# Block 2's depthwise convolution with the weighed pixels stationary and the bump tables moving

## The edit

The operands of block 2's convolution change places. The weighed pixels are now the stationary operand: a tile holds four image rows (64 pixels) for two bump indices, 128 partitions, so each image needs four row groups times two. The bump tables are the moving operand, cut to the output rows that a group of input rows can reach (13, 9, 13 and 9 rows of 16 pixels; the first product of an image takes all 16 rows, to write the whole region). The result comes out with channels on the partitions, so the copy and the transposes back are gone, and VectorE adds it to xs from PSUM. For the first three quads of images the stationary tile has 128 columns: 96 channels of one image and 32 channels of the quad's fourth, so that four images take three products; ScalarE then gathers the fourth image from three pieces (pick_fourth). The last quad's images go one by one. v2 is written twice side by side, so that its transposes give both copies of the pixels. The tables of the bumps shrink from 4 x 24 x 16 to 2 x 17 x 16 elements a partition and are made in place. The order of the pieces is new on every engine, the tables BANK and FREE with it, and there are ten uses of blank products instead of four (13 blank products in place of 7).

```diff
+PQ = 3
+NH = NPT // 2
+GROUPS = ((1, 0, 13), (0, 0, 9), (2, 3, 16), (3, 7, 16))
...
-        v2 = [sb(f"v2{i}", [C, N]) for i in range(2)]
-        xw = [sb(f"xw{i}", [128, NPT, 2, NP, C]) for i in range(2)]
-        y_pix = [sb(f"y_pix{i}", [128, 2, NP, C]) for i in range(2)]
+        v2 = [sb(f"v2{i}", [C, NP, 4, 2, 64]) for i in range(2)]
+        xw = [sb(f"xw{i}", [128, 4, 4, NH, 128]) for i in range(2)]
+        late = sb("late", [C, PIX])
...
             def transpose_v2(p):
                 pe.wait_ge(s["v2_done"], p + 1)
-                freed(pe, "v2", p)
-                for ci in range(2):
-                    for i in range(NP):
-                        at, o = i * PIX + ci * HALF, (ci * NP + i) * C
-                        last = nc.tensor.transpose(own("v2", p)[:, o:o + C], v2[p % 2][:, at:at + HALF],
+                for i in range(NP):
+                    freed(pe, "v2", 2 * p + i)
+                    for g in range(4):
+                        last = nc.tensor.transpose(own("v2", 2 * p + i)[:, g * C:(g + 1) * C], v2[p % 2][:, i, g, :, :].rearrange("p a b -> p (a b)"),
                                                    w("ident", 0, C)[:, 0:C])
                 last.then_inc(s["v2_back"], 1)
 
-            def convolve(p, co):
-                if co == 0:
-                    if p == 0:
+            def convolve(q, k):
+                if k % 2 == 0:
+                    if q == 0 and k == 0:
                         pe.wait_ge(s["bumps_done"], 1)
-                    freed(pe, "conv", p)
-                for j, (n, ci) in enumerate([(n, ci) for n in range(NPT) for ci in range(2)]):
-                    if co == 0 and j in (0, NPT):
-                        pe.wait_ge(s["xw_done"], 2 * p + 1 + j // NPT)
-                    r = P8 * (1 + co - ci)
-                    last = mm(own("conv", p)[:, co * NP * C:(co + 1) * NP * C],
-                              bumps[:, n, r:r + P8, :].rearrange("p a b -> p (a b)"),
-                              xw[p % 2][:, n, ci, :, :].rearrange("p a b -> p (a b)"), start=j == 0, stop=j == 2 * NPT - 1)
-                if co == 1:
+                    freed(pe, "conv", 2 * q + k // 2)
+                packed = q < PQ
+                pe.wait_ge(s["xw_done"], 4 * q + 4 if packed else 4 * q + k + 1)
+                m = 128 if packed else C
+                for j, (g, a, _) in enumerate(GROUPS):
+                    for h in range(NH):
+                        b = H if j == 0 and h == 0 else GROUPS[j][2]
+                        last = mm(own("conv", 2 * q + k // 2)[0:m, k % 2 * PIX + a * W:k % 2 * PIX + b * W], xw[q % 2][:, k, g, h, 0:m],
+                                  bumps[:, h, a - 4 * g + PAD2:b - 4 * g + PAD2, :].rearrange("p a b -> p (a b)"),
+                                  start=j == 0 and h == 0, stop=j == 3 and h == NH - 1)
+                if k % 2 == 1 or packed and k == 2:
                     last.then_inc(s["conv_done"], 1)
-
-            def transpose_convolved(p):
-                pe.wait_ge(s["y_pix_done"], p + 1)
...
-            def copy_convolved(p):
-                act.wait_ge(s["conv_done"], p + 1)
...
+            def pick_fourth(q):
+                act.wait_ge(s["conv_done"], 2 * q + 2)
+                after(act, "add2_done", 2 * q)
+                for k in range(3):
+                    last = f(late[32 * k:32 * k + 32, :], own("conv", 2 * q + k // 2)[C:128, k % 2 * PIX:(k % 2 + 1) * PIX], ACT.Copy)
+                last.then_inc(s["fourth_done"], 1)
...
                 for i in range(NP):
-                    last = f(v2[p % 2][:, i * PIX:(i + 1) * PIX], xs[:, image(p, i)], ACT.Identity,
+                    twice = xs[:, image(p, i)].rearrange("p (g n) -> p g n", g=4).unsqueeze(2).broadcast_to([C, 4, 2, 64])
+                    last = f(v2[p % 2][:, i, :, :, :], twice, ACT.Identity,
                              bias=shift[:, 1, p, i:i + 1], scale=rstd[:, 1, p, i:i + 1])
                 last.then_inc(s["v2_done"], 1)
...
             def add2(p):
-                dve.wait_ge(s["back_done"], p + 1)
+                q, a = p // 2, p % 2
+                dve.wait_ge(s["conv_done"], p + 1)
+                parts = [own("conv", p)[0:C, i * PIX:(i + 1) * PIX] for i in range(NP)]
+                if q < PQ and a == 1:
+                    dve.wait_ge(s["fourth_done"], q + 1)
+                    parts[1] = late[:, :]
...
             def weigh(p):
+                q = p // 2
                 dve.wait_ge(s["v2_back"], p + 1)
...
-                after(dve, "conv_done", p - 1)
-                pixels = own("v2", p)[:, 0:2 * NP * C].rearrange("p (b c) -> p b c", c=C).unsqueeze(1)
-                for n in (0, 2):
-                    shape = [128, 2, 2 * NP, C]
-                    scales = w("wb")[:, n * C:(n + 2) * C].rearrange("p (n c) -> p n c", c=C).unsqueeze(2)
-                    tt(xw[p % 2][:, n:n + 2, :, :, :].rearrange("p n a b c -> p n (a b) c"), pixels.broadcast_to(shape),
-                       scales.broadcast_to(shape), ALU.mult).then_inc(s["xw_done"], 1)
+                after(dve, "conv_done", 2 * q - 2)
+                scales = w("wb").rearrange("p (h c) -> p h c", c=C)
+                for i in range(NP):
+                    k = p % 2 * NP + i
+                    pixels = own("v2", 2 * p + i)[:, 0:4 * C]
+                    if q < PQ and k == 3:
+                        for h in range(NH):
+                            last = tt(xw[q % 2][:, 0:3, :, h, C:128], pixels.rearrange("p (g k m) -> p k g m", g=4, k=3),
+                                      scales[:, h, :].rearrange("p (k m) -> p k m", k=3).unsqueeze(2).broadcast_to([128, 3, 4, 32]),
+                                      ALU.mult)
+                    else:
+                        shape = [128, 4, NH, C]
+                        last = tt(xw[q % 2][:, k, :, :, 0:C], pixels.rearrange("p (g c) -> p g c", c=C).unsqueeze(2).broadcast_to(shape),
+                                  scales.unsqueeze(1).broadcast_to(shape), ALU.mult)
+                    last.then_inc(s["xw_done"], 1)
...
```

The orders of the five engines are rewritten throughout; around block 2, TensorE's changes like this (cut):

```diff
             transpose_v2(0)
             change0(6)
             change0(7)
-            convolve(0, 0)
-            means(0, 4)
-            convolve(0, 1)
-            means(1, 2)
             transpose_v2(1)
             block1_products(3)
-            transpose_convolved(0)
-            means(0, 5)
-            convolve(1, 0)
+            means(1, 2)
+            convolve(0, 0)
+            convolve(0, 1)
+            transpose_v2(2)
+            means(1, 3)
+            convolve(0, 2)
             means(2, 0)
```

More of the change, by code:

```diff
@@ L100 @@
 BANK = {
[L101 to L110, removed]
[5 rows of a table removed]
[L116 to L123, removed]
+    "blank": (0, 1, 1, 0, 5, 3, 3, 0, 2, 2,),
+    "pow": (0, 2,),
+    "bias": (3,),
+    "means0": (1, 3, 5, 6,),
+    "filter": (2,),
+    "proj": (1, 0, 0, 6,),
+    "ln": (4, 3, 6, 5, 3, 2, 5, 0,),
+    "h1": (4, 4, 2, 2,),
+    "scan": (3, 4, 5, 3,),
+    "gate": (4, 5, 6, 4, 3, 2, 2, 3,),
[5 rows of a table added]
+    "conv": (6, 1, 3, 7, 5, 2, 0, 4,),
+    "means3": (3, 5, 2, 1, 4, 0, 5, 5,),
+    "mix": (7, 1, 1, 1, 5, 6, 2, 6,),
+    "spectrum": (1, 5, 3, 4, 5, 6, 2, 6,),
+    "inverse": (5, 4, 2, 6, 2, 6,),
+    "gap": (5, 5,),
+    "out": (6, 4, 0, 2, 6, 4, 1,),
     "tap": (2, 6,),
@@ L127 @@
 FREE = {
-    "blank": ((), (), (), (),),
+    "blank": ((), (("mom0_done", 1),), (("mom0_done", 1),), (("powers_done", 5),), (), (("h_scaled_done", 2),),
+        (("h_scaled_done", 2),), (("gu_done", 3),), (("tg_done", 6),), (("tg_done", 6),),),
     "pow": ((), (),),
     "bias": ((),),
[L131 to L141, removed]
@@ L256, in build @@
         toep = sb("toep", [128, 2, 2, 256])
[L257 to L260, removed]
+        rinv = sb("rinv", [128, NH])
+        axd, axa, ax = (sb(n, [128, NH, W]) for n in ("axd", "axa", "ax"))
+        ayd, aya, ay = (sb(n, [128, NH, WIN]) for n in ("ayd", "aya", "ay"))
+        bumps = sb("bumps", [128, NH, WIN, W])
         diags = sb("diags", [128, 6 - FS, PT, 128])
         warm = sb("warm", [128, 1])
-        blank = sb("blank", [128, 512])
         bank = [ctx.enter_context(nc.psum_tensor(f"bank{i}", [128, 512], F32)) for i in range(8)]
@@ L391, in warm_up @@
                 for _ in range(n):
-                    mm(own("blank", i)[:, :], blank[:, 0:128], blank[:, :], start=True, stop=True)
+                    mm(own("blank", i)[:, :], ge[:, 0:128], ge[:, :], start=True, stop=True)
             def first_powers():
@@ L542, in transpose_convolved @@
-            def transpose_convolved(p):
-                pe.wait_ge(s["y_pix_done"], p + 1)
-                freed(pe, "back", p)
-                for i in range(NP):
-                    for co in range(2):
-                        at = i * PIX + co * HALF
-                        last = nc.tensor.transpose(own("back", p)[0:C, at:at + HALF], y_pix[p % 2][:, co, i, :], w("ident"))
-                last.then_inc(s["back_done"], 1)
```

(318 more changed lines are left out.)

398 lines of the change are left out of this document (158 added, 240 removed), and 23 rows, old and new, of tables (BANK, FREE).

## The computation

```python
def _L2_conv_ref(x, weight_coord, radius, weights):
    PLANES = 96
    N_POINTS = 4
    KERNEL_SIZE = 11
...
        d = jax.nn.relu(1.0 - jnp.abs(diff).sum(axis=2) / radius)
        kernels = jnp.matmul(weights, d.reshape(1, N_POINTS, K * K)).reshape(PLANES, K, K)
        kernels = jnp.flip(jnp.transpose(kernels, (0, 2, 1)), axis=1)
...
    pad = KERNEL_SIZE // 2
    out = lax.conv_general_dilated(x, kernels[:, None, :, :], window_strides=(1, 1), padding=[(pad, pad), (pad, pad)], dimension_numbers=('NCHW', 'OIHW', 'NCHW'), feature_group_count=PLANES)
...
    x = x + _L0_conv_ref(_gn(x), ...)   # gated state space block
    x = x + _L1_conv_ref(_gn(x), ...)   # maximum over shifted images, 1 x 1 convolution, gelu
    x = x + _L2_conv_ref(_gn(x), L2_conv_weight_coord, L2_conv_radius, L2_conv_weights)
    x = x + _L3_conv_ref(_gn(x), ...)   # 8 x 8 Fourier filter, 3 x 3 depthwise convolution, gate
```

## Baseline

| | |
|---|---|
| median of 3 runs | 173.04 us (172.13 to 173.07) |
| the profiled execution | 172.75 us, span 170.8 us |
| TensorE products busy | 155.5 us (91%), 848 records |
| TensorE weight loads busy | 115.1 us (67%) |
| VectorE busy | 137.8 us (81%), 387 instructions |
| ScalarE busy | 108.7 us (64%), 373 instructions |
| GpSimd busy | 63.7 us (37%), 116 instructions |
| mean granted TensorE clock | 0.979 |

### Profiler output for the unedited kernel

How to read it: one execution, slowest core, us unless ns; L and a number is a source line. 1 busy time by engine, 2 the same in 40 slices (tenths; PEclk the granted TensorE clock), 3 DMA queues, 4 the chain that set the end, 5 groups by cost and what they waited for, 6 DMA issues and landing times.

```text
span 170.8 us, 2980 instructions
## 1 busy us (share of the span) xinstructions
PE 155.5 (91%) x848; PEld 115.1 (67%) x848; DVE 137.8 (81%) x387; ACT 108.7 (64%) x373; POOL 63.7 (37%) x116
## 2 busy tenths in 40 slices
PE   6999189999899998999999999999999999998662
PEld 3446066767666763979788967998989996634130
DVE  0587994548789997999865997998999964999983
ACT  3075477999999797988989777927444366412110
POOL 8073659199655345339235523240022004000000
PEclk9999858999999999999999999999999999999999
DMA  5990180021121100000000000000100001110023
GB/s 138 296 274 22 33 111 16 21 41 24 33 34 35 33 4 2 0 0 4 0 0 6 0 2 0 0 4 0 46 0 4 0 0 37 57 46 4 2 74 110
DMA packets 7816, 6.46 MB, mean 38 GB/s; under 512 B 5012, under 2 KB 6228, under 8 KB 7800
## 3 DMA queue, kind: packets, MB, share of 16 engines
q1 hardware_dynamic: 7800, 6.27, 15.5%
HBM read 3.12 MB, written 1.57 MB: 27 GB/s over the span
## 4 chain that ended last, share of the span: by engine, by line
PE 64%; ACT 14%; DVE 10%; issue 4%; POOL 3%; DMA 3%; SPq 1%; DVEq 0%; ACTq 0%; POOLq 0%
PE bank L536 25%; PE bank L392 6%; PE bank L557 4%; DVE conv L1520 4%; PE bank L513 3%; PE bank L514 3%; PE bank L564 3%; PE bank L572 3%; DMA lines<-strip 3%; ACT pixel_squares L824 3%; PE bank L584 2%; PE bank L499 2%; PE bank L603 2%; PE bank L548 2%; ACT vh L812 2%
## 5 line engine op out<-in xcount | busy, mean ns | idle before, releaser
L536 PE MATMUL bank<-xw,bumps 128*128 128x192 f32 x256 | 44.5, 328 | 0.0
L1174 POOL TENSOR_TENSOR rstd<-var,weights 96x2 f32<-96x2 f32 x24 | 21.0, 874 | 56.7 <-DVE var L1430 56.7
L536 PEld LDWEIGHTS bank<-xw,bumps 128*128 128x128 f32 x256 | 41.4, 190 | 0.8 <-issue 0.5
L1502 DVE SCALAR_TENSOR_TENSOR conv<-tpad,weights,conv 128x528 f32<-128x528 f32 x32 | 24.5, 765 | 0.6
L869 ACT ACTIVATE squared<-xs 96x256 f32<-96x256 f32 x48 | 19.4, 408 | 7.2 <-DVE xs L1424 5.6
L1464 DVE TENSOR_TENSOR xw<-bank,weights 128x768 f32<-128x768 f32 x16 | 14.5, 949 | 2.1 <-PE bank L536 1.1
L1163 POOL TENSOR_SCALAR xs<-xs,rstd0p,shift 96x256 f32<-96x256 f32 x16 | 11.6, 736 | 5.7 <-ACT vh L812 5.7
L913 ACT ACTIVATE v<-xs,shift,rstd 96x256 f32<-96x256 f32 x16 | 8.7, 591 | 4.9 <-POOL shift L1176 4.9
L392 PE MATMUL bank<-blank 128*128 128x512 f32 x14 | 9.7, 830 | 1.3 <-POOL blank L1129 1.3
L488 PEld LDWEIGHTS bank<-h,g2t 128*96 128x96 f32 x64 | 8.2, 177 | 3.1 <-issue 1.6
L1170 POOL TENSOR_TENSOR ln_rstd<-ln_var,weights 128x8 f32<-128x8 f32 x4 | 8.0, 1997 | 5.6 <-DVE ln_var L1387 5.6
(11 more groups left out here) (156 smaller groups left out, 347.4 us busy)
## 6 DMA issues: line engine op xcount, KB each, us to landing
xs<-x_channels SPq DMA_DIRECT2D x4, 384.0 KB, 7.3
out_channels<-xs SPq DMA_DIRECT2D x7, 192.0 KB, 2.1
seq<-gu SPq DMA_DIRECT2D x16, 32.0 KB, 2.1
lines<-strip SPq DMA_DIRECT2D x4, 128.0 KB, 4.1
weights<-weights_packed SPq DMA_DIRECT2D x1, 493.5 KB, 10.2
weights<-weights_packed SPq DMA_DIRECT2D x1, 349.5 KB, 5.2
weights<-weights_packed SPq DMA_DIRECT2D x1, 336.5 KB, 7.1
weights<-weights_packed SPq DMA_DIRECT2D x1, 315.0 KB, 6.3
```

The lines of the kernel that those rows point to most:

```text
L536: last = mm(own("conv", p)[:, co * NP * C:(co + 1) * NP * C], bumps[:, n, r:r + P8, :].rearrange("p a b -> p (a b)"), xw[p % 2][:, n, ci, ...
L1174: tt(rstd[:, b, p, :], var[:, b, p, :], w("mhalf", 0, C)[:, 0:2], ALU.pow).then_inc(s[f"rstd{b + 1}_done"], 1)
L1502: last = stt(acc, src, weights, acc, ALU.mult, ALU.add)
```

## Expected

TensorE was taken to bound block 2's convolution: 9.7 us of products and 3.5 of transposes back saved, 2.6 of transposes added, about 10.6 us less. A good half, 6.5 us, paid: 173.0 to 166.5 us, range 161.5 to 171.5.

## Timing with the edit

Faster: a run takes 4.3% less time than it did.

| | before | after |
|---|---|---|
| median of 4 runs | 172.58 us (171.99 to 173.07) | 165.62 us (164.12 to 172.39) |
| ratio | | 0.957, 95% interval 0.947 to 0.966 |
| profiled execution, span | 172.75 us, 170.8 us | 164.12 us, 161.4 us |
| TensorE products busy | 155.5 us | 147.9 us |
| VectorE busy | 137.8 us | 136.1 us |

Faster by 4.3%, 7.4 us of 172.58.

A forecast was written before the change was run, and what follows sets the result against it.

The forecast's parts named there:

- The size of the work: Block 2's convolution and transposes: TensorE loses about 10.6 us in the busy stretch.
- the 13 groups of eight products: Block 2's convolution on TensorE: about 2.47 us a group, 32.1 us in place of 41.8, saving 9.7 us.
- The 32 added transposes: Transposes of v2 on TensorE: 0.33/4 us each, 2.6 us added.
- The transposes back: Block 2 on TensorE: 0.44 us for each of eight pairs go, saving 3.5 us.
- ScalarE's work: Eight copies exchanged for three small picks and twice as wide normalisations: about even.
- How much of it is paid: Whole kernel: a good half of TensorE's 10.6 us shows in the time, 6.5 us.
- The next limit: Over 75 to 125 us: VectorE, busy 43.4 of 50 us, has 13% to give and becomes the next limit.
- The blank products: Six added early, where TensorE waits for other engines anyway: cost counted as 0 to 1 us.
- The last stretch: Diagonal products, taps and outputs from 150 us on: as before.
- The feared way to the slower side: Four quads: TensorE idle 3 us at each, blanks lose 1 us, giving 175.4 us; slower by over 1% had chance 0.10.

## Looking back

### Why the time came out as predicted, and which terms were off

**The main cause.** The changed kernel is faster because TensorE has less to do where TensorE sets the pace. With the work it had lost put back into the changed kernel (three more groups of products and eight repeated ones, 10.8 us), and the blank products, the bank tables and all orders but ScalarE's three small copies kept as changed, the kernel took 172.52 us against 172.49 us for the kernel before beside it and 165.62 us for the changed kernel. That is one execution, at a mean granted clock of 0.995 against 0.977 to 0.979, so it shows that the new orders by themselves brought no gain, but not that they cost nothing. With only the three groups put back, two executions took 169.6 and 171.2 us. Each microsecond put back made the convolution's stretch, from its first to its last product, one microsecond longer: 55.3, 62.7 and 66.0 us for 0, 7.4 and 10.8 us of added work. The two longer stretches are from profiles in which the convolution began 8.5 and 9.0 us later, after a time at half clock; by the spans of undisturbed executions, 6.6 of 7.4 and 8.7 of 10.8 us were paid.

**The size of the work: right to about a microsecond a term.** The prediction priced the 13 groups of eight products at 2.47 us each by their columns; the chain after has most of them at 2.47 us. It took 9.7 us off for the convolution; TensorE's busy time there fell by 10.4 (44.5 to 34.1). Four of a group's eight products have only 144 columns, and the group still came out at 1.70 ns a column, the price of the 192-column products before, so the weight loads of the narrow products added nothing. The 32 added transposes cost 2.6 us, as predicted (busy 4.1 to 6.7 us). The transposes back were put at 3.5 us; their busy time was 4.8. ScalarE's work was put at about even; it rose by 2.3 us (108.7 to 111.0).

**How much of it is paid: mis-sized.** The prediction said that VectorE, busy 43.4 of 50 us, would become the next limit, so that only a good half of the 10.6 us would show (6.5 us). TensorE stayed full for 70 us, and VectorE followed, 9.6 to 9.9 of 10 us in the second half of the convolution, with no wait of TensorE for it but 0.3 us. The median span fell by 8.7 us (170.7 to 162.0), about 0.8 of the work removed; what was not paid shows outside the stretch, which began 4.0 us later and was followed by 1.8 us more. The median time of all four executions fell by 7.0 us. That this lies so near the 6.5 forecast is in part luck: the four include one at a lower clock, and without it the median is 164.88 us, 7.7 us less. Besides, the changed kernel's undisturbed executions lasted 2.7 to 2.9 us longer than their spans and the kernel before 1.8 to 2.0. What fills that extra microsecond outside the span was not found; two executions of the kernel without the six added blank products had 2.7 and 1.8 us there, so it need not belong to the change.

**The next limit: right that it is close, not borne out that it is VectorE alone.** Leaving out half of the remaining products, some 16 us of TensorE, shortened the median span by 0.7 us (160.7 and 162.0 us against 161.4 to 163.5; by the ratio of the times about 2 us), and half of VectorE's weighing beside it, 6.5 us, by about 0.5 us more. So with these orders the change takes nearly all that there was to gain from TensorE. The prediction named VectorE; the run without half of its weighing does not bear that out as the sole limit. What the next limit is stays open. With half of the products, TensorE waited 6.3 us for ScalarE's normalised input of block 2, and the granted clock fell from 1.00 to 0.50 at 88 us, after three of these waits; with half of the weighing left out too it was 0.59 and 0.56 from 75 to 95 us. The Trainium skill, page "TensorE: Matmul & The Clock Gate", section "HAM oscillation — how this bites in real kernels", describes a kernel whose waits for data between bursts of products throttled the engine again each time; the traces of these two executions agree with that.

**The blank products: right.** Taking the six added ones out left the time as it was (ratio to the kernel before 0.957 in both), though TensorE was busy 1.9 us less. They are no part of the gain. Nor does a better early clock seem to be one: in the kernel before, six more blank products raised it from 0.77 to 1.00 between 15 and 25 us, and that kernel was 2.0% slower (interval 1.5 to 2.5). What a full early clock without blank products would be worth was not measured.

**The last stretch: not quite as before.** The prediction left it unchanged. From the last convolution product to the end it took 33.7 us instead of 31.9. VectorE has 30.2 us of work there where it had 24.9, and is busy 9.7 to 9.8 of 10 us until 155 us. With the work put back the same part took 33.9 and 33.8 us, so its length goes with the new orders and not with TensorE's work.

**The feared way to the slower side did not happen.** Waiting for whole quads of images could have left TensorE idle 3 us at each of the four quads. TensorE waited 0.3 us in all for weighed pixels. The first product of the convolution did come 4.0 us later (72.4 instead of 68.4 us), with other blocks' products done in the meantime.

**What each half of the change is worth.** With the operands exchanged but every image in products of its own, the kernel was only 1.2% faster than before (ratio 0.988, interval 0.982 to 0.995, from two executions). The larger part comes from carrying four images in three products: 13 groups instead of 16, 7.4 us of TensorE and 6.6 us of span.

### What to carry to other kernels

Look whether exchanging the operands of a product turns the result the right way round and lets idle stationary columns carry another image: here 96 of 128 columns would have been in use, and filling the rest was worth more than the exchange itself. To predict what removed work gives, look for a stretch in which that engine is busy all the time, even when a second engine is nearly full: here VectorE was busy 89% of the convolution's stretch before and 91% after, and about 0.8 of TensorE's removed work was still paid. Then halve the remaining work in a run of its own, which tells at once whether more of the same is worth writing.

### What the runs showed of the hardware that was not expected

The same early orders ran at either clock level. In the profile of the kernel that gives every image products of its own (called unpacked below) the granted clock was 0.50 from 15 to 25 us, in the changed kernel's 1.00, with TensorE busy 10 of 10 us in both:

```profile
15.00:25.00 10.00, 10.00 (x30) 6.21 (x28) 3.88 (x17) 2.23 (x15) 1.55 (x4) 0.50 0.00 1
```

```profile
15.00:25.00 10.00, 10.00 (x53) 6.34 (x52) 8.63 (x32) 8.40 (x41) 6.43 (x13) 1.00 0.40 56
```

Thirty records in ten microseconds against 53; the convolution then began at 80.9 us instead of 72.4, and another execution of the same unpacked kernel had a mean clock of 1.00 and took 169.6 us instead of 179.34. The orders of all engines up to there are the same in both kernels. In the unpacked profile the clock fell at about 10 us, right after two microseconds in which TensorE was busy only 0.56 us, and came back at about 30 us; TensorE was busy all of the time in between, so that alone did not bring the full clock back. But in the changed kernel's profile TensorE was busy even less in the same two microseconds, 0.19 us, and the clock stayed at 1.00. What decides it was not found.
